# Transfers, conversions and table loads of an attention-plus-MLP kernel put elsewhere in the order, and zero matmuls put ahead of the first one

**Trace summary.** One profiled execution on the slowest core, in us unless ns is written; L12 is line 12 of the kernel. 1 busy time (PEld: TensorE's weight loads), 2 busy tenths in 40 slices (PEclk: granted clock), 3 DMA queues, 4 the chain that ended last, 5 costly groups with the idle time before them and its releaser, 6 DMA issues.

```text
span 1552.3 us, 22533 instructions; the slowest of 8 cores (1543.0 to 1552.3 us)
## 1 busy us (share of the span) xinstructions
PE 1501.4 (97%) x8306; PEld 705.7 (45%) x8402; DVE 488.3 (31%) x838; ACT 393.2 (25%) x613; POOL 177.7 (11%) x161
## 2 busy tenths in 40 slices
PE   5899999999999979999999999999999999999998
PEld 2345454544545434444444444444444444444443
DVE  1445656556565532112121121112111211112112
ACT  1134243333424342121121122113112112112111
POOL 3023223231222110000000000000000000000001
PEclk9999999999999989999999999999999999999999
DMA  9967989996424736220030021011012002002001
GB/s 138 181 152 162 186 150 157 182 164 125 124 74 114 218 100 198 95 82 1 17 91 3 1 68 41 1 62 48 0 42 68 1 28 82 1 9 74 0 1 55
DMA packets 76587, 127.86 MB, mean 82 GB/s; under 512 B 12480, under 2 KB 45248, under 8 KB 75456
## 3 DMA queue, kind: packets, MB, share of 16 engines
q1 hardware_dynamic: 66240, 89.97, 19.6%
q0 software_dynamic: 10096, 36.18, 16.1%
q10 hardware_dynamic: 144, 0.26, 0.0%
HBM read 120.59 MB, written 48.23 MB: 109 GB/s over the span
## 4 chain that ended last, share of the span: by engine, by line
PE 87%; DMA 5%; SPq 4%; issue 1%; POOL 1%; ACT 1%; DVE 1%; another core or an unknown queue 0%; POOLq 0%; DVEq 0%; ACTq 0%
PE ps L289 21%; PE ps L395 21%; PE ps L274 20%; PE ps L232 11%; PE ps L366 6%; PE ps L239 6%; SPq L796 3%; DMA wv_bf<-wv 2%; DMA xr<-x 1%; DMA kl<-kz 1%; SPq L817 1%; PE ps L315 1%; PE ps L338 1%; PE ps L384 1%; PE ps L330 1%
## 5 line engine op out<-in xcount | busy, mean ns | idle before, releaser
L289 PE MATMUL ps<-x_fm,wgu 128*128 128x512 bf16 x1536 | 366.1, 381 | 5.2 <-ACT silu_s L628 5.2
L274 PE MATMUL ps<-x_fm,wgu 128*128 128x512 bf16 x1536 | 363.2, 379 | 0.0
L395 PE MATMUL ps<-wd_bf,h_fm 128*128 128x512 bf16 x1457 | 319.5, 379 | 1.6
L447 DVE TENSOR_TENSOR h_fm<-silu_s,ps 128x512 bf16<-128x512 bf16 x192 | 132.1, 688 | 496.8 <-PE ps L289 461.2
L628 ACT ACTIVATE silu_s<-ps 128x512 bf16<-128x512 f32 x192 | 114.6, 597 | 483.4 <-PE ps L274 483.2
L289 PEld LDWEIGHTS ps<-x_fm,wgu 128*128 128x128 bf16 x1536 | 150.6, 98 | 188.0 <-issue 9.0
L274 PEld LDWEIGHTS ps<-x_fm,wgu 128*128 128x128 bf16 x1536 | 150.5, 98 | 182.1 <-issue 1.6
L395 PEld LDWEIGHTS ps<-wd_bf,h_fm 128*128 128x128 bf16 x1488 | 145.6, 98 | 175.6
L641 ACT ACTIVATE sqs<-h1f 128x1024 bf16<-128x1024 f32 x63 | 66.4, 1054 | 393.2 <-DVE h1f L498 287.9
L728 POOL TENSOR_SCALAR h1f<-h1f,stats 128x1024 f32<-128x1024 f32 x31 | 37.0, 1194 | 907.1 <-DVE stats L551 907.1
L366 PE MATMUL ps<-wo_bf,y_fm 128*128 128x512 bf16 x508 | 116.7, 383 | 4.5 <-DMA wo_bf<-wo 4.3
(11 more groups left out here) (70 smaller groups left out, 723.8 us busy)
## 6 DMA issues: line engine op xcount, KB each, us to landing
xr<-x SPq DMA_DIRECT2D x32, 512.0 KB, 8.2
out<-h1f SPq DMA_DIRECT2D x31, 512.0 KB, 2.7
kl<-kz SPq DMA_DIRECT2D x512, 16.0 KB, 4.5
x1t_scr<-x_tm SPq DMA_DIRECT2D x32, 256.0 KB, 9.1
x1y_scr<-x1y SPq DMA_DIRECT2D x32, 256.0 KB, 5.7
wgu_scr<-wgu POOLq DMA_DIRECT2D x16, 512.0 KB, 12.8
x_fm<-x1y_scr SPq DMA_DIRECT2D x32, 256.0 KB, 5.5
wgu<-wgu_scr SPq DMA_DIRECT2D x4, 2048.0 KB, 15.8
```

What stands on the lines that cost most here:

```text
L274: ins = e.matmul(ps[:, b, :], pairs[hc // 4][:, 0, kc, (hc % 4) * P:(hc % 4 + 1) * P], x1_fm[:, f % 2, :, kc, :], start=(kc == 0), stop=(k ...
L289: ins = e.matmul(ps[:, b, :], pairs[hc // 4][:, 1, kc, (hc % 4) * P:(hc % 4 + 1) * P], x1_fm[:, f % 2, :, kc, :], start=(kc == 0), stop=(k ...
L395: ins = e.matmul(ps[:, b + n2, :], h_fm[:, hc, cc * P:(cc + 1) * P], wd[:, hc, n2 * 512:(n2 + 1) * 512], start=(hc == 0), stop=(hc == H3C ...
L447: e.tensor_tensor(h_fm[:, hc, :], silu_s[:, n % 2, :], ps[:, up_bank(f, hc), :], ALU.mult).then_inc(sem["h"], 1)
```

**Starting point.**

| what | value |
|---|---|
| time, three runs | 1555.13, 1666.5, 1710.18 us (median 1666.5) |
| the profiled execution: its own time / its span | 1553.91 / 1552.3 us |
| PE busy | 1501.4 us, 97% of the span |
| VectorE, ScalarE, GpSimd busy | 488.3, 393.2, 177.7 us |
| PE busy in 0-10, 10-20, 20-30 and 30-40 us | 0.00, 7.53, 6.39, 10.00 us |
| granted TensorE clock in the same stretches | 1.00, 1.00, 0.93, 0.90 |
| PE busy and granted clock in 540-560 us | 14.18 us, 0.86 |
| DMA share in 10-20, 20-30, 30-40 and 40-50 us | 1.06, 1.05, 1.04, 1.05 |
| PE busy in 800-1500 us | 698.95 of 700 us |

**Task.**

```python
qkv = x @ Wqkv_w.T + Wqkv_b            # 16 heads of 64
k = k * scale
scores = einsum('bhld,bhmd->bhlm', q, k)
y = einsum('bhlm,bhmd->bhld', scores * causal, v)
x = layernorm(x + y @ out_w.T + out_b)
wg, wu, wd = w_gate / 127, w_up / 127, w_down / 127     # int32 weights, hidden 3072
h = silu(x @ wg.T) * (x @ wu.T)
x = layernorm(x + h @ wd.T)
```

**Change tried.**

- The key weights `wqa` come in eight pieces of one contraction block in place of four of two, and the first projections wait piece by piece.
- VectorE zeroes `S_sb` first of all, and PE then multiplies it by itself 26 times (128x512 each) before it waits for anything else. GpSimd no longer zeroes it.
- The bias rows `vb_bc` and `ob_bc` go behind `wv`'s first half and behind `wo`. The loads of `xr` wait for the halves of `wo`, no longer for `wv`.
- The keys of chunks 15 and 31, which no later chunk reads, are no longer turned, moved or copied; `turns(G)` counts those that are.
- A slot converts one piece of weights in place of two.
- Pairs 2 to 4, and the MLP's second input tile behind them, are loaded in slot 29 in place of slot 28.
- In the last five slots a Sqrt of a constant goes ahead of `root` and a Silu of a constant behind it.

```diff
+def turns(G):
+    return G - G // 16
+WARM = 26
...
-                for st in range(4):
-                    e.wait_ge(sem["xs%d" % st], 16)
-                    e.wait_ge(sem["wqa%d" % st], 16)
+                for kc in range(DC):
+                    if kc % 2 == 0:
+                        e.wait_ge(sem["xs%d" % (kc // 2)], 16)
+                    e.wait_ge(sem["wqa%d" % kc], 16)
                     for j in range(8):
-                        for kc in (2 * st, 2 * st + 1):
...
+            e.wait_ge(sem["zero"], 1)
+            for _ in range(WARM):
+                e.matmul(ps[:, 0, :], S_sb[:, 0, :], S_sb[:, 0:4, :].rearrange("p a n -> p (a n)"),
+                         start=True, stop=True)
+            e.wait_ge(sem["const"], 5)
             first_projections()
...
+            e.memset(S_sb[:], 0.0).then_inc(sem["zero"], 1)
             e.wait_ge(sem["cols"], 16)
...
-                if G + 2 < CHUNKS:
+                if G + 2 < CHUNKS and (G + 2) % 16 < 15:
                     turn_k(G + 2)
...
+                if G > CHUNKS - 5:
+                    e.activation(spare[:, G % 4:G % 4 + 1], eps[:], AF.Sqrt)
                 root(G)
-                if G + 1 < CHUNKS:
+                if CHUNKS - 5 <= G < CHUNKS - 1:
+                    e.activation(spare[:, 4 + G % 4:5 + G % 4], eps[:], AF.Silu)
+                if G + 1 < CHUNKS and (G + 1) % 16 < 15:
                     k_tokens(G + 1)
...
-                e.dma_start(out=wqa[:, 2 * st:2 * st + 2, :, :], in_=wqa_h[st],
-                            max_dma_last_dim=8192).then_inc(sem["wqa%d" % st], 16)
+                for kc in (2 * st, 2 * st + 1):
+                    e.dma_start(out=wqa[:, kc, :, :], in_=wqa_h[kc],
+                                max_dma_last_dim=8192).then_inc(sem["wqa%d" % kc], 16)
...
-            e.dma_start(out=vb_bc[:], in_=vb_h.partition_broadcast(P)).then_inc(sem["vb"], 16)
             for n2 in range(2):
                 e.dma_start(out=wv[:, n2, :, :], in_=wv_h[n2],
                             max_dma_last_dim=8192).then_inc(sem["wv%d" % n2], 16)
+                if n2 == 0:
+                    e.dma_start(out=vb_bc[:], in_=vb_h.partition_broadcast(P)).then_inc(sem["vb"], 16)
             load_x_fm(1)
-            e.dma_start(out=ob_bc[:], in_=ob_h.partition_broadcast(P)).then_inc(sem["ob"], 16)
             for n2 in range(2):
                 e.dma_start(out=wo[:, n2, :, :], in_=wo_h[n2],
                             max_dma_last_dim=8192).then_inc(sem["wo%d" % n2], 16)
+            e.dma_start(out=ob_bc[:], in_=ob_h.partition_broadcast(P)).then_inc(sem["ob"], 16)
...
                 if G >= 3:
-                    convert(2 * (G - 3))
-                    convert(2 * (G - 3) + 1)
+                    convert(G - 3)
...
             move_k(0)
-            e.wait_ge(sem["wv1"], 16)
+            move_k(1)
+            e.wait_ge(sem["wo0"], 16)
             load_xr(0)
-            move_k(1)
+            e.wait_ge(sem["wo1"], 16)
             load_xr(1)
             for G in range(CHUNKS):
                 if G == CHUNKS - 6:
                     load_x1f(0)
-                if G == CHUNKS - 4:
+                if G == CHUNKS - 3:
                     e.wait_ge(sem["proj"], 24 * TILES)
                     load_pair(2)
                     load_pair(3)
                     load_pair(4)
                     load_x1f(1)
-                if G + 2 < CHUNKS:
+                if G + 2 < CHUNKS and (G + 2) % 16 < 15:
                     move_k(G + 2)
```

More of the change, by code:

```diff
@@ L32 @@
 SEMAPHORES = (
-    "const", "cols", "vb", "ob", "wo0", "wo1", "xf0", "xf1", "xr0", "xr1", "tm0", "tm1", "fm0", "fm1",
-    "xs0", "xs1", "xs2", "xs3", "wqa0", "wqa1", "wqa2", "wqa3", "wqb0", "wqb1", "wqb2", "wqb3", "wv0", "wv1",
+    "const", "zero", "cols", "vb", "ob", "wo0", "wo1", "xf0", "xf1", "xr0", "xr1", "tm0", "tm1", "fm0", "fm1",
+    "xs0", "xs1", "xs2", "xs3", "wqa0", "wqa1", "wqa2", "wqa3", "wqa4", "wqa5", "wqa6", "wqa7", "wqb0", "wqb1", "wqb2", "wqb3", "wv0", "wv1",
     "cv2", "cv3", "cv4", "cv5", "cvd",
@@ L130, in build_core_program @@
     xT_h = nc.dram_tensor("xT", [TILES, P, DC, 512], F32, kind="ExternalInput").ap()
-    wqa_h = nc.dram_tensor("wqa", [4, P, 2048], F32, kind="ExternalInput").ap()
+    wqa_h = nc.dram_tensor("wqa", [DC, P, D], F32, kind="ExternalInput").ap()
     wqb_h = nc.dram_tensor("wqb", [4, P, DC * 256], F32, kind="ExternalInput").ap()
@@ L201, in build_core_program @@
     eps, _ = at("eps", [P, 1], F32)
+    spare, _ = at("spare", [P, 8], F32)
     stats, _ = at("stats", [P, 3, 8], F32)
@@ L243, in first_projections @@
             def first_projections():
-                for st in range(4):
-                    e.wait_ge(sem["xs%d" % st], 16)
-                    e.wait_ge(sem["wqa%d" % st], 16)
+                for kc in range(DC):
+                    if kc % 2 == 0:
+                        e.wait_ge(sem["xs%d" % (kc // 2)], 16)
+                    e.wait_ge(sem["wqa%d" % kc], 16)
                     for j in range(8):
-                        for kc in (2 * st, 2 * st + 1):
-                            ins = e.matmul(ps[:, j, :], wqa[:, kc, j, :], x_fm[:, 0, kc, :],
-                                           start=(kc == 0), stop=(kc == DC - 1))
-                        if st == 3:
+                        ins = e.matmul(ps[:, j, :], wqa[:, kc, j, :], x_fm[:, 0, kc, :],
+                                       start=(kc == 0), stop=(kc == DC - 1))
+                        if kc == DC - 1:
                             ins.then_inc(sem["proj"], 1)
@@ L346, in update_state @@
                     return
-                e.wait_ge(sem["ktev"], G + 1)
+                e.wait_ge(sem["ktev"], turns(G) + 1)
                 if g == 0:
@@ L398, in down @@
                 ins.then_inc(sem["dn"], 1)
-            e.wait_ge(sem["const"], 6)
+            e.wait_ge(sem["zero"], 1)
[3 more added lines that the diff above has]
+            e.wait_ge(sem["const"], 5)
             first_projections()
@@ L469, in turn_k @@
             def turn_k(t):
-                T, c = t // 4, t % 4
+                T, c, n = t // 4, t % 4, turns(t)
                 for N in (24 * T + 6, 24 * T + 7):
@@ L474, in turn_k @@
                     e.wait_ge(sem[name], count)
-                if t > 1:
-                    e.wait_ge(sem["kl%d" % (t % 2)], 256 * (t // 2))
-                e.transpose(kz[:, t % 2, :].rearrange("p (j f b) -> p j f b", j=4, b=32),
+                if n > 1:
+                    e.wait_ge(sem["kl%d" % (n % 2)], 256 * (n // 2))
+                e.transpose(kz[:, n % 2, :].rearrange("p (j f b) -> p j f b", j=4, b=32),
                             qk[T % 2][:, 8:16, c * P:(c + 1) * P].rearrange("p f (j a) -> p j f a", a=32),
@@ L649, in k_tokens @@
             def k_tokens(G):
-                e.wait_ge(sem["kl%d" % (G % 2)], 256 * (G // 2 + 1))
-                if G > 0:
-                    e.wait_ge(sem["S"], s_evacs(G) // 2)
+                n = turns(G)
+                e.wait_ge(sem["kl%d" % (n % 2)], 256 * (n // 2 + 1))
+                if n > 0:
+                    e.wait_ge(sem["S"], n)
                 e.activation(k_tm[:].rearrange("p (f i b) -> p f i b", f=DC, b=32),
-                             kl[:, G % 2, :, :].rearrange("p i (f b) -> p f i b", b=32),
+                             kl[:, n % 2, :, :].rearrange("p i (f b) -> p f i b", b=32),
                              AF.Copy).then_inc(sem["ktev"], 1)
             e.wait_ge(sem["kscale"], 1)
-            e.wait_ge(sem["const"], 6)
+            e.wait_ge(sem["zero"], 1)
+            e.wait_ge(sem["const"], 5)
             for idx in range(0, 16, 2):
@@ L742, in _ @@
             e.memset(eps[:], EPS).then_inc(sem["const"], 1)
-            e.memset(S_sb[:], 0.0).then_inc(sem["const"], 1)
             for j in range(4):
@@ L789, in move_k @@
             def move_k(t):
-                e.wait_ge(sem["kz"], t + 1)
-                if t > 1:
-                    e.wait_ge(sem["ktev"], t - 1)
+                n = turns(t)
+                e.wait_ge(sem["kz"], n + 1)
+                if n > 1:
+                    e.wait_ge(sem["ktev"], n - 1)
                 for i in range(4):
                     for j in range(4):
-                        e.dma_start(out=kl[32 * j:32 * j + 32, t % 2, i, :],
-                                    in_=kz[32 * i:32 * i + 32, t % 2, 256 * j:256 * j + 256],
-                                    ).then_inc(sem["kl%d" % (t % 2)], 16)
+                        e.dma_start(out=kl[32 * j:32 * j + 32, n % 2, i, :],
+                                    in_=kz[32 * i:32 * i + 32, n % 2, 256 * j:256 * j + 256],
+                                    ).then_inc(sem["kl%d" % (n % 2)], 16)
             def store_x1(G):
@@ L865, in _ @@
                 store_x1(G)
-            e.wait_ge(sem["ktev"], CHUNKS)
+            e.wait_ge(sem["ktev"], turns(CHUNKS))
             e.wait_ge(sem["op"], CHUNKS)
@@ L901 @@
```

(2 more changed lines are left out.)

**Outcome.** Change in run time: -1.2%.

The changed kernel took 1537.7 us (median of four runs, 1537.3 to 1540.2); against the kernel before the ratio is 0.9882, 95% interval 0.9857 to 0.9906, so 1.2% faster. The 1666.5 us in the table ahead is a median over runs of which two (1666.5 and 1710.2 us) were disturbed; every time and ratio from here on is taken over undisturbed runs alone (1555.1 and 1558.2 us before). The profiled execution took 1537.8 us, its span 1535.9 us against 1552.3, and the spans of the cores lie between 1531.8 and 1535.9 us, where before they lay between 1543.0 and 1552.3.

What follows compares the result with a forecast made beforehand. PE was taken to bound the kernel, busy for 97% of the span. About 9 us at the start and 9 us at the end of the chunks summed to 18 us off 1554 us: 1536 us, between 1524 and 1552 us.

Steps and rivals of the forecast that it cites:

- the end of the chunks: Last chunks: waits for token-major keys, slow matmuls behind them and part of the silu waits go, about 9 us.
- within 2%: Whole kernel: time stays within 2% of the kernel before, chance 0.90.
- the start: First loads: shorter waits for key weights, output weights and values, about 9 us in all.
- the middle of the chunks: Middle chunks: fewer conversions a slot leave it as it is, since PE is 98% busy there.
- The wait of 5.5 us for the keys of chunk 30: Around 550 us: PE's 5.5 us wait for token-major keys goes, with loads one slot later and no key move behind.
- The dropped keys: End of the chunks: the last key copy leaves ScalarE; about 2 us of 5.2 us of silu waits go.
- The table loads: End of the chunks: the dummy functions shift table loads by little.
- the small pieces: Start, wait for the key weights: the smaller piece gives back about 1 us of the first 11.5 us.
- the fewer matmuls behind the last piece: Start: eight matmuls left behind the last key-weight piece in place of sixteen, 1.7 us.
- the zero matmuls: Start, inside the first wait for key weights: given 1 us, the clock being already granted in full at 10 to 20 us.
- the order: Start: xr loads leave the output weights' way, taking most of a 4.3 us wait; values' 2.2 us wait shrinks about 1.5.
- The way to a slower end: Pair weights arrive after their gates: each late pair could cost 12 us; two late, about 1560 us.

**Why the prediction held in its total and not in its terms.**

**The main cause** of the 1.2% is the end of the chunks: later loads of the MLP's weights and input tile together with the dropping of keys that nothing reads. They take 9.2 of 15.2 us from the median core (56.7 to 50.9 us from chunk 28 to 31, 978.5 to 975.1 from there to the end, each read from where PE first reads the running state in a chunk), and the same two stretches come out at 50.7 and 975.2 us when these two parts alone are put into the kernel before. Neither part pays without the other: with the loads back in the earlier slot the kernel took 1552.0 us, with the keys kept 1549.7, against 1537.7 for the whole change, and their median cores needed 1037.7 and 1036.7 us from chunk 28 to the end, where the kernel before needed 1035.2 and the changed one 1026.0. The end is not all of it: with the two parts alone the kernel took 1552.1 us, 0.4% less than before, because its chunks 2 to 28 took up to 419.1 us on a core. The second cause is the single conversion a slot: with two put back the kernel took 1545.4 us.

**The total: near, as a sum with two failed terms.** 1536 us was forecast, 1537.7 measured, within the range of 1524 to 1552, and "within 2%" came. Measured from the 1554 us that the sum started from, 16 us came of the 18. The terms that failed are the start, put at 9 us, and the middle of the chunks, put at nothing.

**The end, forecast at 9 us: right, 9.2 us on the median core**, 10.9 between the two profiled cores. The wait of 5.5 us for the keys of chunk 30 went, as reasoned: SyncE's queue runs in order, and the key moves no longer stand behind the loads of the weight pairs and of the input tile. The prediction put the hold of 12.27 us down to the input tile's load; that was one of the tile's four loads, and the pair loads right ahead of it were still under way. The matmuls at the 1.2 GHz level behind that wait and behind the silu wait (3.57 and 3.43 us for eight, 1.73 at 2.4 GHz) went with them: from 500 to 620 us the granted clock is 1.00 throughout, where it was 0.86 to 0.96 between 540 and 600. One reason was too small. The dropped keys were counted only as a copy that leaves ScalarE (about 2 us of the silu waits); with these keys kept, PE waited 9.95 us for silu, because ScalarE blocks in the copy of keys whose moves SyncE has not yet issued. The table loads were rightly given nothing: without them the kernel took 1538.2 us.

**The start, forecast at about 9 us: the first step that failed, 2.3 us on the median core** (chunk 2 reads its state at 98.9 us in place of 101.2). The prediction added up what each wait would lose, as if PE then ran on. But the DMA engines are full until about 75 us (share 1.00 or more in each 10 us from 10 to 70 us on every core, 0.90 and 0.77 at 74 to 76 us on the profiled ones), and PE runs into the next transfer. The 3.7 us for the small pieces, the fewer matmuls behind the last piece and the zero matmuls come to nothing when the loads keep their old order: with only that order put back, chunk 2 reads its state at 101.6 us. So the gain needs the order, priced at about 5.3 us; putting the old order back costs 2.7 us at chunk 2 and 2.4 us of time. Whether the small pieces and the zero matmuls help beside the new order stays open. The order does what was said at the output weights, and gives part back one chunk later: the residual's input `xr` now lands at 77 us, GpSimd adds the bias only then, and PE waits 0.8 us for the residual and 1.6 us for k_tm, with eight matmuls of 3.03 us behind.

**The middle, forecast at 0: the other step that failed, 2.6 us on the median core** and up to 7.5 on the slowest in that stretch (416.4 us from chunk 2 to 28 against the 408.9 that most cores reach after). "PE is 98% busy there" was read from one core. Two conversions a slot keep the DMA engines so full (share 0.81 to 0.94 from 100 to 300 us on the cores before, 0.61 to 0.83 after) that key moves come late at times, on some cores: PE waited up to 4.4 us for the keys' copy in the kernel before, at most 1.1 us after. In that stretch the cores took 409.5 to 416.4 us, and with one conversion a slot 408.9 to 410.2. With two conversions put back the kernel took 1545.4 us, 7.7 more, with 409.4 to 419.4 us in that stretch.

So the total owes something to luck: a start that gave less than forecast and a middle that gave more nearly cancel. Between the two profiled cores, the slowest of their runs, the start gave 4.0 us where 9 were forecast, the middle 1.5 for 0 and the end 10.9 for 9: 5 us too much and 3.4 too little leave the 1.6 us between the forecast of 18 and the 16.4 of the spans. **The way to a slower end** that was named, gates waiting for pair weights that come late, did not happen: no wait of PE for them shows on any core of either trace. The price of 12 us a pair had been taken from the input tile's load; the three pair loads themselves were issued in 3.79 us before and 1.63 us after.

**What to carry to other kernels.**

Sum the waits of a stretch only if PE is not fed by one saturated resource there; where it is, a wait that is taken away comes back at the next transfer, and a mark that both kernels pass (here the state's read in a chunk) shows what is left. On several cores, read each stretch on every core: the slowest one sets the time, and a wait that is rare on the profiled core may be the gain. Look at what stands behind a long issue in an in-order queue, and at what was issued right ahead of it. Drop work for data that nobody reads: it can block engines that are needed.

**What the runs showed of the hardware.**

A DMA's issue can be long because of what was issued ahead of it. The four strided loads of an MLP input tile (256 KB each) took 2.46 us of SyncE's queue in the MLP of the changed kernel, and 24.93 us behind three pair loads of 2 MB each, where one of the four alone took 22.21 us; before the change it was 14.53 us behind the same pair loads. The DMA share was 0.97 to 1.05 meanwhile (530 to 555 us, after). That it is the unfinished pair loads that hold the next issue is read from this and from no run that moves the tile's load away from them.

Many small issues also add up. Sixteen key moves of 16 KB, with a median of 0.575 us each, held SyncE's queue for 10 to 13 us of a chunk of 15.7 us in the changed kernel. The Trainium skill, "DMA: Bandwidth & Descriptors", section "Issuing engines are not separate DMA queues", calls the time that the sequencer takes to start a DMA usually small relative to the DMA. For a single key move the trace agrees: 0.575 us against 3.7 us (median) from issue to landing. For the sixteen together the issuing is the longer part.

A table load on ScalarE, in slot 28 of the changed kernel (timeline, start us, us):

```profile
523.09 1.05 ACT L655 ACTIVATE sqs<-h1f 128x1024 bf16<-128x1024 f32 x1
524.03 0.20 ACT L655 ACTIVATION_READ_ACCUMULATOR sqs<-h1f 128x1 f32 x1
524.25 1.28 ACT L693 ACT_TABLE_LOAD   x1
525.54 0.20 ACT L693 ACTIVATE spare<-eps 128x1 f32<-128x1 f32 x1
```

The load took 1.28 us, and the next function began 0.01 us after it. The Trainium skill, "ScalarE: Activation LUTs", section "What ACT_TABLE_LOAD costs", gives about 1283 ns for the load, with which this agrees, and a drain of about 1380 ns beside it, which these rows do not show. Two such loads a chunk stand in ScalarE's chain with or without the early functions, which is why moving them moved nothing.
